# A tile's own rows are added to x on VectorE and not through an identity matmul

**Profiler page.** The page is one execution under the profiler, slowest core; times in us unless marked ns, Lnnn a source line. Parts: engine busy times, 40 slices in busy tenths (PEclk is TensorE's granted clock), DMA queues, the critical chain, the costliest instruction groups (busy, mean ns, idle before and its releaser), DMA issues.

```text
span 1701.3 us, 32277 instructions
## 1 busy us (share of the span) xinstructions
PE 1384.7 (81%) x8002; PEld 1129.1 (66%) x8002; DVE 1341.1 (79%) x4705; ACT 641.8 (38%) x1673; POOL 1181.8 (69%) x893
## 2 busy tenths in 40 slices
PE   5999968798988887999999999997511228999996
PEld 4777755555555666877888787886411117999996
DVE  6888859998888787888988888885309986778786
ACT  6777452222222222332333333333202446444443
POOL 5111228888888888888888888888867742667775
PEclk9999969899999898999999999999855559999998
DMA  9920056777766667777777777777668721000000
GB/s 298 411 100 0 1 174 93 106 90 89 86 89 90 88 88 101 96 98 99 108 98 102 99 103 102 99 101 95 84 93 263 236 75 55 25 25 25 25 25 28
DMA packets 161771, 172.62 MB, mean 101 GB/s; under 512 B 16053, under 2 KB 155746, under 8 KB 161672
## 3 DMA queue, kind: packets, MB, share of 16 engines
q0 software_dynamic: 78336, 71.34, 37.3%
q1 hardware_dynamic: 81472, 98.40, 17.7%
q10 hardware_dynamic: 1864, 1.85, 0.4%
HBM read 61.20 MB, written 110.32 MB: 101 GB/s over the span
## 4 chain that ended last, share of the span: by engine, by line
DMA 29%; PE 17%; issue 17%; POOL 10%; DVE 7%; POOLq 1%; DVEq 1%; ACT 1%; SPq 0%; ACTq 0%
DMA sums_d<-arena,rows_to 28%; POOL sums_d L650 9%; PE bank L1798 8%; PE bank L1785 8%; DVE x L1344 1%; DVE h L1266 1%; DVE h L1265 1%; DVE hT L1214 1%; DVE stats L1308 1%; DVE hT L1219 0%; DVE hT L1211 0%; PE bank L1667 0%; DMA arena<-sums_d 0%; DMA hid<-in_L_ffn_W_dram 0%; DVE mv L1314 0%
## 5 line engine op out<-in xcount | busy, mean ns | idle before, releaser
L650 POOL DMA_INDIRECT sums_d<-arena,rows_to x544 | 852.9, 1568 | 195.0 <-issue 116.2
L1667 PE MATMUL bank<-arena,hT 128*128 128x256 f32 x1088 | 275.8, 399 | 0.0
L933 ACT COPY arena<-bank 128x512 f32<-128x512 f32 x272 | 159.4, 586 | 294.7 <-PE bank L1667 273.4
L1667 PEld LDWEIGHTS bank<-arena,hT 128*128 128x128 f32 x1088 | 210.4, 202 | 28.1 <-ACT arena L933 0.2
L617 POOL TENSOR_TENSOR rstd<-var,half_power 128x1 f32<-128x1 f32 (+2 forms) x87 | 62.1, 714 | 231.5 <-ACT var L864 141.6
L926 ACT COPY hT<-bank 128x512 f32<-128x512 f32 x136 | 79.7, 586 | 313.4 <-PE bank L1657 313.4
L1677 PE MATMUL bank<-h,hT 128*128 128x294 f32 (+2 forms) x480 | 143.4, 399 | 50.3 <-DVE h L1246 46.2
L1657 PEld LDWEIGHTS bank<-hT 128*128 128x128 f32 x1088 | 146.4, 199 | 55.8 <-issue 41.5
L1657 PE MATMUL bank<-hT 128*128 128x128 f32 x1088 | 153.0, 285 | 21.1 <-issue 13.5
L1266 DVE TENSOR_SCALAR h<-iota,hT 128x128 f32<-128x128 f32 x441 | 163.7, 372 | 0.0
L1214 DVE TENSOR_SCALAR hT<-iota,edge 128x128 f32<-128x128 f32 x544 | 154.4, 370 | 0.0
(11 more groups left out here) (238 smaller groups left out, 3169.5 us busy)
## 6 DMA issues: line engine op xcount, KB each, us to landing
sums_d<-hT SPq DMA_DIRECT2D x40, 640.0 KB, 11.7
arena<-sums_d SPq DMA_DIRECT2D x96, 256.0 KB, 3.8
arena<-table_d SPq DMA_DIRECT2D x136, 128.0 KB, 2.5
sums_d<-arena,rows_to POOLq DMA_INDIRECT x544, 3.8
h<-table_d SPq DMA_DIRECT2D x54, 128.0 KB, 3.2
out_dram<-edge SPq DMA_DIRECT2D x12, 512.0 KB
table_d<-h SPq DMA_DIRECT2D x6, 896.0 KB, 4.3
x<-in_x_dram SPq DMA_DIRECT2D x5, 896.0 KB
```

What stands on the lines that cost most here:

```text
L650: pool.indirect_dma_start(out=sums_d[j], out_offset=bass.IndirectOffsetOnAxis(ap=rows_to[:, n, j:j + 1], axis=0), in_=sums[:, n * K + j, : ...
L933: nc.scalar.copy(sums[:, n * K + 2 * c:n * K + 2 * c + 2, :], bank[2 + c][:, :].rearrange("p (k n) -> p k n", n=D)).then_inc(s_sums, 1)
L1667: last = mm(bank[2 + c][:, (j % 2) * D:(j % 2 + 1) * D], mixT[:, n % 2, j, :], window[:, n * K + (j if gathered else 0), :], start=True, s ...
```

**Old kernel.**

| what | before |
|---|---|
| median of 3 runs | 1704.37 us (1704.0 to 1704.38) |
| profiled execution, its own time | 1702.94 us |
| span of its trace | 1701.3 us |
| busy over the span: PE, DVE, ACT, POOL | 81%, 79%, 38%, 69% |
| busy in 900 to 1000 us: PE, DVE, ACT, POOL | 92.72, 84.48, 33.15, 83.84 us |
| busy in 1200 to 1280 us: PE, DVE, ACT, POOL | 23.96, 15.77, 11.02, 58.93 us |
| granted TensorE clock in 900 to 1000 us | 1.00 |
| identity matmuls, L1703, in 800 to 1100 us | 60 records of 379 ns, for 30 tiles |
| starts of the folds, L1274 | 711.6 to 1188.3 us |
| starts of the adds after the loop, L1344 | 1279.3 to 1385.0 us |

**Computes.**

```python
# x (6250, 256), src and dst (100000,), dst sorted; N = 6250, E = 100000
support = layernorm(x) @ W + b
rows = concatenate([src, arange(N)])          # each node also has an edge to itself
cols = concatenate([dst, arange(N)])
vals = concatenate([edge_weight, ones(N)])
deg = segment_sum(vals, cols)
dis = deg ** -0.5
xs = support * dis[:, None]                   # "table_d" in the kernel
agg = segment_sum(xs[cols] * vals[:, None], rows)
x = x + agg * dis[:, None]
x = x + ffn(layernorm(x))                     # expert FFN: top 2 of 8 experts, chosen once
```

**Change tried.** In `apply` the matmul of the identity with the own rows is gone, and with it TensorE's wait for their load. VectorE gets a new operation, `fold_own`, which computes x = own * dis + x for the tile two turns back, ahead of the fold of the tile three turns back. The load of the own rows now waits for this operation and not for `apply`.

```diff
 def own_in(u, ul, n):
-    wait_from(sp, s_app, u - (BU - 1))
+    wait_from(sp, s_ownin, u - (BU - 1))

+def fold_own(u, ul, n, i):
+    dve.wait_ge(s_own[n], 16 * i + (16 - 16 * B0))
+    rows = TAIL if ul == NT - 1 else P
+    uu = slice(u, u + 1) if isinstance(u, int) else bass.ds(u, 1)
+    xt = x[0:rows, uu, :].rearrange("p o d -> p (o d)")
+    nc.vector.scalar_tensor_tensor(out=xt, in0=own[n][0:rows, :], scalar=dis[0:rows, uu], in1=xt,
+                                   op0=ALU.mult, op1=ALU.add).then_inc(s_ownin, 1)

 def fold(u, ul):
     dve.wait_ge(s_app, u + 1)
+    dve.wait_ge(s_ownin, u + 1)

 # dve_turn
     if 0 <= ul < NT:
         onehots(u, ul)
+    if 2 <= ul <= NT + 1:
+        fold_own(u - 2, ul - 2, (n - 2) % BU, i if n == 2 else i - 1)
     if 3 <= ul <= NT + 2:
         fold(u - 3, ul - 3)

 # apply
     for s in range(NS):
-        mm(bank[6 + ul % 2][:, 0:D], aT[ul % 2][:, s, :], near[:, s, :], start=(s == 0), stop=False)
-    pe.wait_ge(s_own[n], 16 * i + (16 - 16 * B0))
-    rows = TAIL if ul == NT - 1 else P
-    mm(bank[6 + ul % 2][:, 0:D], ident[0:rows, :], own[n][0:rows, :], start=False, stop=True).then_inc(s_app, 1)
+        last = mm(bank[6 + ul % 2][:, 0:D], aT[ul % 2][:, s, :], near[:, s, :], start=(s == 0), stop=(s == NS - 1))
+    last.then_inc(s_app, 1)
```

More of the change, by code:

```diff
@@ L351, in gnn_ffn_kernel @@
         s_own = [sem(f"s_own{n}") for n in range(BU)]
+        s_ownin = sem("s_ownin")
         s_of = sem("s_of")
@@ L1692, in build, with apply @@
                 last.then_inc(s_built, 1)
-            def apply(u, ul, n, i):
+            def apply(u, ul):
                 if ul == 0:
@@ L1726, in pe_turn @@
                     if 2 <= ul <= NT + 1:
-                        apply(u - 2, ul - 2, (n - 2) % BU, i if n == 2 else i - 1)
+                        apply(u - 2, ul - 2)
             def pe_messages(gathered):
```

**Outcome.** Change in run time: +0.15%.

The changed kernel takes 1706.47 us, median of 22 runs (1704.95 to 1709.33), against 1704.23 us for the kernel before in the same series (1702.36 to 1705.39, 22 runs). The ratio is 1.0015, with a 95% interval of 1.0009 to 1.0022: slower by 2.2 us, small but clear of the noise. The execution that was profiled took 1707.05 us, with a span of 1705.4 us; that of before had 1702.94 and 1701.3 us, so the two traces stand 4.1 us apart, more than the medians.

The account below looks back on a forecast made before the run. The prediction took GpSimd's issue of scatters to bound the stage, with TensorE's relief buying nothing and VectorE's added work coming out of its waits. The sum was 1704.4 + 0, so 1704.4 us, between 1701.5 and 1708.0 us.

Parts of the forecast that it names:

- VectorE's slack: In the stage, 700 to 1190 us: 41.9 us of waits for scatters were to absorb 23 us of added work.
- what paces the stage: From 700 to 1190 us GpSimd's issue of scatters sets the pace: one each 1.88 us, 7.5 us a block of four.
- TensorE's relief: Identity matmuls gone from the stage: two records of 379 ns for each of 49 tiles, 37 us at most, gaining nothing.
- the length of the operation: VectorE's new operation on x takes 0.47 us, also with both inputs in SBUF; 23 us over 49 tiles.
- The rival: VectorE's operation from SBUF takes 1.5 us beside GpSimd's work, adding 73 us; kernel near 1735 us; slower by over 0.2%: 0.13.
- all of the added work comes out of VectorE's waits: In the stage VectorE runs ahead, row numbers being wanted only three blocks later, so 23 us of work add 0.
- the slack of a turn: VectorE's waits for scatters in the stage, 2.6 us for each of some 16 turns, against 1.4 us added.
- the second sum of slack: Another 22.4 us in the stage that VectorE waits ahead of the comparison of rows on L1211.

**Why the prediction was right in the main and missed the rest.**

The forecast was no change, 1704.4 us with a range of 1701.5 to 1708.0 us. The measured 1706.47 us lies in the range, and the change of 0.15% is within the 0.2% that was called the likeliest outcome; but it is a real loss of 2.2 us, and the sum had said zero. That the loss stayed inside 0.2% wasn't worked out and was in part luck: the prediction took VectorE's slack to be nearly twice the added work, and where tiles follow each other without a break the two are about equal.

**The main cause of the outcome.** The stage is paced by GpSimd's issue of scatters, and the identity matmul was never on that path: with it alone taken out the kernel ran at 0.9998 of the time before (0.9989 to 1.0007). The 2.2 us come from VectorE's new operation of 0.47 us a tile: with it and its waits alone put into the kernel before, the ratio was 1.0020 (1.0011 to 1.0029). It costs time because of where it stands, ahead of the comparison of rows with which VectorE begins the next block and for which TensorE waits. With the same operation behind that comparison the ratio was 1.0002 (0.9993 to 1.0011). How lateness there reaches GpSimd is read from the changed kernel's trace and from that with the operation twice; the profiled execution with the operation added alone was a fast one, 1704.38 us, and shows no scatter held for more than the usual gap.

**Right: what paces the stage.** Before, 129 scatters start 1.88 us apart between 860 and 1100 us, with gaps of 0.30 us whatever the releaser. After, most gaps are the same 0.30 us. Two readings were loose: 1.54 us is the median of a scatter, and it is the mean of 1.57 us that gives 1.88 us with the gap; and GpSimd's busy share over 1200 to 1280 us is 74%, as the scatters end at 1266 us; up to 1265 us it is the 84% of before, and they start 1.86 us apart with no tiles left.

**Right, but mis-sized: TensorE's relief buys nothing.** It was put at 37 us of work, two records of 379 ns for each of 49 tiles. The two records overlap: between 800 and 1100 us the 60 records cover 17.8 us, 0.59 us a tile, so 29 us.

**Right: the length of the operation.** 0.47 us was expected and 0.473 us is its median; the longest of 49 took 0.479 us. The total, 23 us, was put too high for the same reason as TensorE's: the records overlap, and VectorE's busy time between 700 and 1200 us rose by 17.8 us (407.6 to 425.4 us). The rival, 1.5 us each beside GpSimd's work and 1735 us in the end, did not come about.

**Wrong: that all of the added work comes out of VectorE's waits.** VectorE's waits for scatters fell from 41.9 us to 14.0 us, so the added work came out of them for the most part, but 2.2 us came through. The step that failed is the argument that the row numbers are wanted only three blocks later and that VectorE therefore runs ahead. That is true of the row numbers. It is not true of VectorE's other product, the comparison: TensorE waits for it, its mixing and message matmuls follow, ScalarE copies the sums, and a scatter needs those. TensorE's waits for the comparison between 860 and 1100 us rose from 4.4 us to 12.2 us; the new operation alone made them 7.5 us, and the missing identity matmuls alone, by which TensorE comes earlier, 8.2 us. After the change 22 scatters between 700 and 1190 us wait for that copy, 9.6 us in all, or 9.6 - 22 x 0.30 = 3.0 us more than their usual gaps; before, none did. The 4.1 us between the two traces are 2.9 us more of GpSimd's idle time (197.9 us after, 195.0 before) and 1.2 us more in the scatters themselves (854.1 and 852.9 us).

**Mis-sized: the slack of a turn.** The prediction spread the 41.9 us evenly, 2.6 us for each of 16 turns, against 1.4 us of added work. The waits lie mostly at the ends of the stage. From 800 to 1100 us, where each of ten turns has its three tiles, there were 14.6 us before, 1.5 us a turn. After the change 4.5 us are left there, 15 waits of 0.30 us each, so VectorE has next to nothing more to give in this stretch.

**Wrong: the second sum of slack.** The prediction named another 22.4 us in which VectorE sat ahead of the comparison. These did not act as slack. They stayed at 23.2 us in the changed kernel, 21.9 us with the operation alone, 23.0 us with it twice and 23.7 us without the fold: whatever VectorE had to do, they did not shrink. Both sums together made the slack look like 64 us for 23 us of work. The forecast did not hang on the second one, since the 41.9 us alone seemed enough.

**How the loss grows.** With the operation twice the kernel took 1720.98 us against 1702.69 us, a ratio of 1.0107: the first 0.47 us a tile cost 2 us, the second 16 us. That fits a slack of 1.5 us a turn, which the first operation nearly uses up. Still VectorE waited 20.1 us for scatters in that kernel. The waits lie in some blocks, the lateness in others.

**TensorE's clock.** After a wait for the comparison TensorE's clock fell from 1.00 to 0.50, and the next eight message records took 3.62 us instead of 1.89 us. The wait was 1.92 us long, another of 1.56 us came ahead of such a dip as well (0.52). Waits of that length don't always end so: after 1.59 us for one-hot matrices in the kernel before, and after 2.49 us for them with the operation moved, the clock stayed at 1.00. A dip makes a late block later, but it isn't enough by itself: without the identity matmul and without the new operation the clock was down to 0.95 and 0.93 in two stretches of 100 us (1.00 and 0.98 before), and the time was that of before. What share of the 2.2 us is the half speed was not isolated.

**Left open.** Taking out the fold of TensorE's sum, with the new waits kept, gave 1.0004 (0.9995 to 1.0013). That points to new waits for and by the own rows' load that cost little or nothing, and so does 1.0002 with the operation moved, where these waits are kept too; but differences of 0.1% are the limit of what these runs resolve, and the upper ends of the intervals leave room for a part of the loss.

**What to carry to other kernels.**

An engine that waits for others is not thereby free: ask for each of its products who waits for it, and put new work behind the product that is wanted soonest, ahead of the one that has blocks of time left. Here the same 0.47 us a tile cost 2.2 us in front of the comparison and nothing measurable behind it. Idle time counts as slack only where it is seen to shrink under load, and it is to be counted in the turns that carry the new work: 2.6 us a turn over the whole stage was 1.5 us a turn where the tiles lie. Taking work from a busy engine (TensorE, 93%) that isn't the pace-setter gained nothing here.

**What the runs showed of the hardware.**

- VectorE's idle time ahead of the comparison of rows that the profile puts down to no releaser (22.4 us in all before) is nearly the same in all seven kernels, 21.9 to 23.7 us. Before, it is six gaps of 3.3 to 3.8 us, 59 to 61 us apart, and six of 0.2 us. In the kernel's code the body of this loop is two turns, about 60 us, so the long gap comes once in each trip. What causes it was not isolated.
- The mean time of a scatter was 1568 ns before, 1570 ns after and with the operation alone, 1569 ns with it moved, and 1582 ns with the operation twice, where the longest was 2291 ns against 1859 ns. Over 544 scatters the step from 1570 to 1582 ns is 6.6 us (854.1 to 860.7 us), a good part of what the second operation cost. The cause was not isolated.
- In the five stretches of 100 us from 700 us on, TensorE's clock was 1.00 four times and then 0.98 before, 0.93 to 0.98 after, and 1.00 three times and 0.97 twice with the operation alone, where all of TensorE's work was kept. Waits of 1.6 and 1.9 us stood ahead of the two dips that were read. Without the identity matmuls the dips came at no cost in time.
- VectorE's operations on 128x256 float32 last 0.47 us each in the trace and start 0.39 us apart when one follows the other.
